# The last four rounds of a software-pipelined kernel, written out in an order of their own

**Profile.** One profiled execution on the slowest core, in us unless ns is written; L12 is line 12 of the kernel. 1 busy time (PEld: TensorE's weight loads), 2 busy tenths in 40 slices (PEclk: granted clock), 3 DMA queues, 4 the chain that ended last, 5 costly groups with the idle time before them and its releaser, 6 DMA issues.

```text
span 1779.0 us, 28293 instructions
## 1 busy us (share of the span) xinstructions
PE 1592.2 (89%) x8584; PEld 1312.5 (74%) x8584; DVE 1269.6 (71%) x4575; ACT 910.2 (51%) x1943; POOL 650.6 (37%) x1005
## 2 busy tenths in 40 slices
PE   6899999998499999987969999999999999999665
PEld 3677787786389999873647878778877877887454
DVE  3467767766237776224578899999999999997751
ACT  2444444443143222226757766677876667764231
POOL 1122222322201010005545556666656656552111
PEclk9899999999599999998989999999999999999886
DMA  9993000000696575636210000000000000000000
GB/s 251 289 290 104 13 18 13 13 13 13 216 306 222 173 208 176 182 120 243 66 34 8 14 20 19 20 14 7 20 19 20 20 14 9 7 14 14 6 6 12
DMA packets 145478, 143.48 MB, mean 81 GB/s; under 512 B 22587, under 2 KB 128524, under 8 KB 145073
## 3 DMA queue, kind: packets, MB, share of 16 engines
q1 hardware_dynamic: 128321, 119.78, 22.1%
q10 hardware_dynamic: 13936, 13.50, 2.3%
q0 software_dynamic: 3072, 8.39, 1.5%
HBM read 87.71 MB, written 53.94 MB: 80 GB/s over the span
## 4 chain that ended last, share of the span: by engine, by line
PE 27%; DVE 20%; issue 3%; ACT 2%; POOL 2%; DMA 0%; POOLq 0%; DVEq 0%; ACTq 0%
PE E_pK L2363 6%; PE E_pK L2322 3%; PE E_pS L2432 2%; DVE E_wk L1853 2%; PE E_pY L2481 2%; DVE E_ex L1785 2%; PE E_pU L2471 2%; PE E_pY L2307 2%; DVE E_st L1718 2%; PE E_pU L2441 2%; PE E_pY L2450 2%; DVE E_m L1846 2%; PE E_pY L2373 1%; PE E_pY L2322 1%; PE E_pT L2301 1%
## 5 line engine op out<-in xcount | busy, mean ns | idle before, releaser
L1294 ACT ACTIVATE F_uT<-F_puT,F_b 128x128 f32<-128x128 f32 x312 | 88.2, 372 | 202.5 <-PE F_puT L1351 142.2
L1351 PEld LDWEIGHTS F_puT<-F_hT,F_W 128*128 128x128 f32 x1248 | 148.7, 197 | 9.8 <-DVE F_hT L1089 7.8
L1351 PE MATMUL F_puT<-F_hT,F_W 128*128 128x128 f32 x1248 | 150.5, 280 | 5.3 <-DVE F_hT L1089 5.3
L1602 POOL TENSOR_SCALAR E_var<-E_mv 128x2 f32<-128x2 f32 x80 | 44.7, 558 | 284.5 <-DVE E_mv L1722 283.0
L1364 PE MATMUL F_py<-C_W,F_uT 128*128 x624 | 141.2, 379 | 0.6 <-DVE C_shared L1101 0.6
L2471 PE MATMUL E_pU<-E_xT,E_W 128*128 128x256 f32 x512 | 123.4, 397 | 6.9 <-ACT E_xT L2197 3.5
L1364 PEld LDWEIGHTS F_py<-C_W,F_uT 128*128 128x128 f32 x624 | 115.5, 190 | 15.1 <-issue 1.0
L2373 PE MATMUL E_pY<-E_Wcv,E_hid 128*128 128x256 f32 x512 | 116.6, 381 | 8.6 <-issue 8.0
L2471 PEld LDWEIGHTS E_pU<-E_xT,E_W 128*128 128x128 f32 x512 | 100.3, 198 | 25.6 <-ACT E_xT L2197 7.1
L2363 PE MATMUL E_pK<-E_cmix,E_Wck 128*128 128x256 f32 x512 | 116.0, 381 | 0.0
L2481 PE MATMUL E_pY<-E_W,E_hid 128*128 128x256 f32 x512 | 115.5, 379 | 0.1
(11 more groups left out here) (436 smaller groups left out, 4130.6 us busy)
## 6 DMA issues: line engine op xcount, KB each, us to landing
F_W<-in_L_ffn_W SPq DMA_DIRECT2D x39, 1024.0 KB, 6.0
sorted_x<-zero SPq DMA_DIRECT2D x8, 4096.0 KB, 31.6
C_W<-in_L_ffn_W ACTq DMA_DIRECT2D x8, 1024.0 KB, 7.3
F_xs<-sorted_x SPq DMA_DIRECT2D x39, 128.0 KB, 2.7
F_b<-in_L_ffn_b SPq DMA_DIRECT2D x39, 128.0 KB, 3.1
sorted_y<-C_shared ACTq DMA_DIRECT2D x39, 128.0 KB, 2.9
context_film<-E_W SPq DMA_DIRECT2D x8, 512.0 KB
out<-E_tB SPq DMA_DIRECT2D x16, 256.0 KB, 2.2
```

Of the source, the lines that this page charges most:

```text
L1294: last = nc.scalar.activation(uT[:, i % 2, f, :], p_uT[:, i % 2, half, (f % 4) * P:(f % 4 + 1) * P], ACT.Gelu, bias=b1[:, i % 2, f:f + 1])
L1351: last = nc.tensor.matmul(p_uT[:, i % 2, half, (f % 4) * P:(f % 4 + 1) * P], W1[:, i % WB, kb, f * P:(f + 1) * P], hT[:, i % 2, kb, :], st ...
```

**Old kernel.**

- median of 3 executions: 1784.23 us (1783.98 to 1785.11)
- the profiled execution: 1780.74 us, its span 1779.0 us
- TensorE matmul busy, whole span: 1592.2 us (89%)
- VectorE busy, whole span: 1269.6 us (71%)
- ScalarE busy, whole span: 910.2 us (51%)
- GpSimd busy, whole span: 650.6 us (37%)
- granted TensorE clock, whole span: 0.951

**Reference program.**

```python
x = x + rr * vv                    # channel mix: Wck (256x1024), squared relu, Wcv (1024x256), gate by Wcr
# state-space layer, here cut to what matters
scores = einsum(x @ Wq, context @ Wk)              # 4 heads, 77 keys a batch in use
attn_mean = mean over heads of softmax(top 32 of scores)
c_t = (attn_mean @ V) * text_mask
u = layernorm(x) * (1 + gate * scale_in) + gate * shift_in      # "film", from c_t
y = irfft(rfft(u) * Kf) + u * D_skip               # as matmuls with a Fourier matrix
y = y * (1 + gate * scale_out) + gate * shift_out
xt = x + y
xt = xt + gelu(layernorm(xt) @ W1 + b1) @ W2 + b2  # W1 256x1024, W2 1024x256
x = x + layernorm(xt)
# output layer
out = x + clip((layernorm(x) @ sign(W).T) * scale + bias, -100, 100)
```

**Change tried.** The loop ends after round 15 on every engine. Behind it each engine has a written-out list of the pieces that were rounds 16 to 19. The instructions are the same, on the same engines; their order is another, in which the pieces of batches 13, 14 and 15 alternate. What the token mixer used until round 15 (the buffers mix, mixB, hD, aa, bb, pp, diff, val, gate, ex4, num and the PSUM banks p_K and p_S) becomes a second home for results of batches 12 to 15, and waits on a batch before give way to waits on the mixer's last use of that place. Two waits are new in all rounds: the statistics of two norms wait until the batch before has been read by GpSimd. The core of the diff:

```diff
...
+        E12, E13, E14, E15 = B - 4, B - 3, B - 2, B - 1
+        wide_S = p_S[:].rearrange("p a (q d) -> p (a q) d", q=2)
+        wide_K = p_K[:].rearrange("p q d -> p (q d)").rearrange("p (a f) -> p a f", a=2)
+
+        def u_of(j):
+            return mix[:, j - E14] if j >= E14 else u[:]
+
+        def fo_of(j):
+            return {E14: mix[:, 2], E15: mixB[:, 1, 1]}[j] if j >= E14 else fo[:]
+
+        def hE_of(j):
+            return mixB[:, 1, 0] if j == E15 else hE[:, j % 2]
+
+        def hET_of(j):
+            return num[:] if j == E15 else xT[:]
+
+        def xb_of(p):
+            return mixB[:, 0, p - E13] if p >= E13 else xb[:]
+
+        def ob_of(p):
+            return (aa, bb, pp, diff)[p - E12][:] if p >= E12 else ob
+
+        def h6_of(p):
+            return hD[:, p % 2] if p >= E12 else n3[:]
+
+        def h6T_of(p):
+            return (val, gate)[p % 2][:] if p >= E12 else xT[:]
+
+        def hid_of(i):
+            return ex4[:].rearrange("p a k q -> p (a k) q") if i in (E13, E15) else hid[:]
+
+        def scores_bank(j):
+            return wide_K if j == E15 else p_S
+
+        def average_bank(j):
+            return p_S[:, 0] if j >= E14 else p_T[:, 0, :]
+
+        def forward_bank(i):
+            return wide_S if i == E15 else p_U[:]
+
+        def inverse_bank(i):
+            return p_K[:, 0:2] if i >= E13 else p_Y[:]
+
+        def network_bank(i):
+            return p_U[:, 0:2] if i == E15 else p_Y[:]
+
+        def turn_6_bank(p):
+            return p_K[:, 2:4] if p >= E12 else p_T[:]
+
+        def project_bank(p):
+            return p_K[:, 2:4] if p >= E12 else p_U[:, 2:4]
...
+            def rstd_4(p):
+                rstd(f["ag4"], L4, f["rs4"], p, (f["x"],))
+
+            def rstd_6(p):
+                rstd(f["ag6"], L6, f["rs6"], p, (f["h6"],))
+
+            def rstd_3(i):
+                rstd(e["ag3"], L3, e["rs3"], i, (e["n3"],))
+                add_b2(i)
+
+            rstd_4(E12)
+            add_norm_bias(E13)
+            add_norm_bias(E14)
+            rstd(e["agE"], LE, e["rsE"], E15, (e["h"],))
+            twice(LE, v2E, rsE, e["rsE2"], E15, (e["n1"],))
+            rstd_3(E13)
+            add_norm_bias(E15)
+            rstd_6(E12)
+            rstd_3(E14)
+            rstd_4(E13)
+            rstd_3(E15)
+            rstd_6(E13)
+            rstd_4(E14)
+            rstd_6(E14)
+            rstd_4(E15)
+            rstd_6(E15)
...
@@ -1912,24 +1994,27 @@
             def scale_out(i):
                 dve.wait_ge(e["yp"], i + 1)
                 dve.wait_ge(e["fo1"], i + 1)
-                v.tensor_tensor(fo[:], p_Y[:], fo[:], ALU.mult).then_inc(e["Yr"], 1)
+                fo = fo_of(i)
+                v.tensor_tensor(fo, inverse_bank(i), fo, ALU.mult).then_inc(e["Yr"], 1)
                 dve.wait_ge(e["Yr"], i + 1)
                 dve.wait_ge(e["hs"], 2 * i + 2)
-                v.tensor_tensor(fo[:], fo[:], hE[:, i % 2], ALU.add).then_inc(e["xt"], 1)
+                v.tensor_tensor(fo, fo, hE_of(i), ALU.add).then_inc(e["xt"], 1)
...
-            for n in range(B + 4):
+            for n in range(B):
                 t, c, j, i, p = n, n - 1, n - 2, n - 3, n - 4
                 if n == 1:
                     dve.wait_ge(d["init"], 10)
@@ -2026,6 +2115,50 @@
                 if 0 <= c < B:
                     keys(c)
 
+            film(E13, 1)
+            add_network(E12)
+            add_channel_mix(E15)
+            spectrum(E13)
+            scores(E14)
+            take(E14, 0)
+            take(E14, 1)
+            take(E14, 2)
+            finish(E15)
+            stats_E(E15)
+            scale_out(E13)
+            take(E14, 3)
+            keys(E15)
+            average(E14)
+            scores(E15)
+            take(E15, 0)
+            take(E15, 1)
+            take(E15, 2)
+            film(E14, 0)
+            take(E15, 3)
+            film(E14, 1)
+            average(E15)
+            spectrum(E14)
+            film(E15, 0)
+            film(E15, 1)
+            scale_out(E14)
+            norm_out(E12)
+            spectrum(E15)
+            add_network(E13)
+            scale_out(E15)
+            norm_out(E13)
+            output(E12)
+            bounded(E12)
+            add_network(E14)
+            norm_out(E14)
+            output(E13)
+            bounded(E13)
+            add_network(E15)
+            norm_out(E15)
+            output(E14)
+            bounded(E14)
+            output(E15)
+            bounded(E15)
+
...
@@ -2291,6 +2447,49 @@
                 if 0 <= j < B:
                     film(j, 1)
 
+            channel_mixes_A(E15)
+            n_E(E14)
+            channel_mixes_B(E15)
+            rectify(E15, 0, 0)
+            rectify(E15, 0, 1)
+            square(E15, 0)
+            rectify(E15, 1, 0)
+            rectify(E15, 1, 1)
+            square(E15, 1)
+            gate_channel(E15)
+            exps_E(E14)
+            h_E(E15)
+            turned_E(E15)
+            n_E(E15)
+            queries(E15)
+            n_3(E13)
+            turned_3(E13)
+            average(E14)
+            exps_E(E15)
+            film(E14, 0)
+            gelu(E13, 0)
+            gelu(E13, 1)
+            film(E14, 1)
+            average(E15)
+            film(E15, 0)
+            film(E15, 1)
+            n_3(E14)
+            turned_3(E14)
+            h_6(E12)
+            gelu(E14, 0)
+            turned_6(E12)
+            n_3(E15)
+            gelu(E14, 1)
+            h_6(E13)
+            turned_3(E15)
+            gelu(E15, 0)
+            gelu(E15, 1)
+            turned_6(E13)
+            h_6(E14)
+            turned_6(E14)
+            h_6(E15)
...
+                    pe.wait_ge(e["sc"], B)
+                elif i == E15:
+                    pe.wait_ge(e["Yr"], E14 + 1)
+                else:
+                    latest(pe, (z["gate2"], n - 1), (d["gate"], n), (f["xf"], n - 4))
                 for a in range(2):
                     for part in range(2):
-                        last = te.matmul(p_Y[:, a, :], inv[:, part, :], tA[:, 2 * a + part, :],
+                        last = te.matmul(inverse_bank(i)[:, a, :], inv[:, part, :], tA[:, 2 * a + part, :],
                                          start=part == 0, stop=part == 1)
                 last.then_inc(e["yp"], 1)
 
             def turn_3(n, i):
                 pe.wait_ge(e["n3"], i + 1)
-                latest(pe, (f["h6T"], n - 4), (z["cB"], n - 1))
...
                                      start=fb == 0, stop=fb == FB - 1)
                 if end == FB:
                     last.then_inc(e["ffp"], 1)
 
             def turn_6(n, p):
                 pe.wait_ge(f["h6"], p + 1)
-                latest(pe, (z["cB"], n - 1), (e["qT"], n - 2), (e["amT"], n - 3), (e["n3T"], n - 4))
-                turn(n3).then_inc(f["T6"], 1)
+                if p == E12:
+                    pe.wait_ge(e["sc"], B)
+                elif p > E12:
+                    pe.wait_ge(f["z"], p)
+                else:
+                    latest(pe, (z["cB"], n - 1), (e["qT"], n - 2), (e["amT"], n - 3), (e["n3T"], n - 4))
+                turn(h6_of(p), turn_6_bank(p)).then_inc(f["T6"], 1)
...
-            for n in range(B + 4):
+            for n in range(B):
...
@@ -2569,6 +2811,52 @@
                 if 0 <= j < B:
                     film(j, 1)
 
+            turn_2(B, E15)
+            scores(E14)
+            forward(E13)
+            channel(B, E15, 0)
+            channel(B, E15, 1)
+            receptance(B, E15)
+            channel_out(B, E15, 0, 0, FB)
+            channel_out(B, E15, 1, 0, FB)
+            inverse(B, E13)
+            turn_E(B, E15)
+            queries_keys(E15)
+            scores(E15)
+            turn_3(B, E13)
+            turn_average(B, E14)
+            hidden(E13, 0)
+            film(E14, 0)
+            hidden(E13, 1)
+            film(E14, 1)
+            forward(E14)
+            turn_average(B, E15)
+            film(E15, 0)
+            network(B, E13, 0, 0, FB)
+            film(E15, 1)
+            inverse(B, E14)
+            forward(E15)
+            network(B, E13, 1, 0, FB)
+            turn_3(B, E14)
+            hidden(E14, 0)
+            turn_6(B, E12)
+            inverse(B, E15)
+            hidden(E14, 1)
+            project(B, E12)
+            turn_3(B, E15)
+            network(B, E14, 0, 0, FB)
+            hidden(E15, 0)
+            network(B, E14, 1, 0, FB)
+            hidden(E15, 1)
+            turn_6(B, E13)
+            network(B, E15, 0, 0, FB)
+            network(B, E15, 1, 0, FB)
+            project(B, E13)
+            turn_6(B, E14)
+            project(B, E14)
+            turn_6(B, E15)
...
```

(24 more changed lines are left out.)

154 lines of the change are left out of this document (106 added, 48 removed).

**Effect.** The edit saved 1.1% of the run time.

| | before | changed |
|---|---|---|
| same chip, median | 1783.98 us (1778.02 to 1785.11, 5 executions) | 1761.84 us (1754.83 to 1780.35, 5 executions) |
| ratio, 95% interval | | 0.9892 (0.9862 to 0.9922) |
| again, on another occasion | 1786.59 us (7 executions) | 1762.99 us (6 executions), ratio 0.9848 (0.9800 to 0.9897) |
| profiled execution, its span | 1780.74 us, 1779.0 us | 1780.35 us, 1778.5 us |

The account below looks back on a forecast made before the run. VectorE's nearly unbroken file through batch 15's scale-out was taken as the bound: 1612 us start + 85 work + 30 idle + 23 end = 1750 us of span, about 1755 us, range 1743 to 1768.

Parts of the forecast that it names:

- the sum: Whole span: 1612 + 85 + 30 + 23 = 1750 us, 29 less than before, giving about 1755 us.
- 24 us to the start of the written-out part: Start of the count: VectorE's new list was followed from 1612 us of the span.
- 85 of VectorE work: VectorE's work still ahead of the end: 91.5 - 6.1 = 85.4 us.
- 23 for the end: Last network matmul to end of span: 23 us of dependent norm, projection and store that doesn't shrink.
- The idle term: VectorE idle in the channel mix and behind batch 15's scale-out, put at 30 us.
- one unbroken file: VectorE's list through batch 15's scale-out: nearly all of its 85.4 us of work would run without a break.
- this debt of TensorE's: Behind VectorE's file, TensorE still owes about half of batch 14's network layer and all of 15's; 17 or 14 us a batch.
- The way to the other side: Fixed lists block one another, TensorE stays at 1.2 GHz throughout, kernel ends at about 1810 us; slower: chance 0.05.

Follow-up runs that it names:

- three moves: Changed kernel with batch 13's output, batch 12's norm and batch 15's average moved in VectorE's list: tail 159.6 us, kernel 1748.25 us, ratio 0.9836.

**Why the prediction was right, and which of its terms was too small.**

**The main cause.** The kernel got faster because the search, average, film and spectrum of batch 15 now run while batch 14 is still under way. In the profiles the scale-out of batch 15 comes 115.8 us behind the mixer's last reciprocal instead of 143.8. From that reciprocal to the end (the tail) the kernel takes 170.7 us instead of 191.3, 20.6 less. In the part of it that the new order fills, up to the residual add of batch 15's network, VectorE does the same 85 us of work and idles 38.5 us instead of 58.5. With the attention of batch 15 put back behind batch 14's film and spectrum, the tail took 181.9 us, although two other inefficiencies, worth 3.3 and 4.4 us by themselves, had been taken out of that kernel. If they are worth as much there, it would have taken about 189.6 us with them, an estimate: nearly all of the gain is gone.

**The forecast and the sum.** The forecast was a gain of 29 us, to 1755, with a range of 1743 to 1768. Measured were 1761.84 us against 1783.98, 22.1 less, with a ratio of 0.9892 (0.9862 to 0.9922), by which the gain is 19 us (14 to 25). The direction was right and the time within the range; the gain was forecast too large. Counted from the reciprocal, the sum was 24 us to the start of the written-out part, 85 of VectorE work, 30 of VectorE idle and 23 for the end. Measured were 24.3, 84.6, 38.5 and 23.35. The idle term was 8.5 us too small, and the other three were right.

**The step that failed.** The prediction called VectorE's work, through the scale-out of batch 15, nearly all "one unbroken file", and put the 30 us of idle time into the channel mix and behind that scale-out. Measured were 0.7 us in the channel mix, where VectorE worked on batches 13 and 14, and 18.7 behind the scale-out, 19.3 together instead of 30. The other 19.2 us lay in the file, for which the sum had nothing: 8.1 waiting for the film's matmuls, 5.6 for those of batch 15's scale-out, 3.4 for the keys of batches 14 and 15, the rest small waits and pauses. So the sum came as near as it did because two errors worked against each other, 11 us too much in the one place and 19 too little in the other; that part is luck.

Nor is the file the bound throughout. With three of the four turns of batch 15's search left out, 9.3 us of VectorE's list, the tail fell by only 0.2 us, and VectorE waited 15.5 us for the film's matmuls instead of 7.1. In the middle of the tail the bound is TensorE's list at the low clock, in which one half of hidden layer 13 stands ahead of each film half of batch 14. VectorE became the bound there only when waits had been removed: with three moves in VectorE's list the tail was 159.6 us, the chain stayed on VectorE for 24 us on end, and 21 added matmuls, which kept the clock at 1.00 there, moved the film of 14 by only 0.1 us.

**What the idle time consisted of.** It was waits that the order of fixed lists makes. Each of these prices is what one edit gives by itself; the 30 us had room for some such waits already, and they don't add to 8.5:

- VectorE stood before the projection and output of batch 13, while batch 15's network was done. With that output moved behind batch 15's residual add, the stretch from batch 14's scale-out to that add shrank by 3.3 us.
- GpSimd's list had a norm of batch 12 ahead of one of batch 14 which was ready first. With the two swapped, the same stretch took 46.6 us instead of 51.0, 4.4 less.
- TensorE's clock. TensorE idled 4.1 us while the residual, the norm and the turn of batch 15 went through VectorE, GpSimd and ScalarE. Behind that gap the granted clock was 0.50 (1.2 GHz) for about 13 us, and it fell again for 4 us behind a wait of 2.7 us for ScalarE. The two halves of a hidden layer that lay in these two stretches took 5.9 and 5.4 us; a half took 3.5 to 3.7 at clock 1.00. With 29 matmuls of no use in TensorE's gaps the clock stayed at 1.00 and the tail fell by 7.8 us.

**What was given back.** At the scale-out of batch 15 the change was 28.0 us ahead (143.8 to 115.8), at the residual add of 15's network 20.8. Before, TensorE had only network layer 15 left there (24.4 us to the add); now it has a part of layer 14 too (31.6 us, in which TensorE was busy 29.6). The prediction had named this debt of TensorE's. It put it at half of layer 14; the trace has a half of its first product and all of its second there, 48 of its 64 matmuls.

**The way to the other side.** TensorE stuck at its lower level throughout, and 1810 us, did not come. Over the stretch up to the last residual add the mean granted clock was 0.89, against 0.86 before.

**The homes.** With three of the second homes given back, the hidden layers of 13 and 15 and the bank of 15's scores, the tail was 172.6 us, 1.9 more. So these three carry little of the gain. What the other homes are worth, and how much the order would gain without them, was not measured.

**A better version.** With the output of batch 13 behind batch 15's residual add, the norm of batch 12 ahead of batch 15's keys and the average of batch 15 ahead of the film of 14, the kernel took 1748.25 us beside 1779.79 of the kernel before, 0.9836 (0.9803 to 0.9870).

**What to carry to other kernels.**

When fixed lists on several engines are interleaved by hand, read each engine's list against the times at which its inputs were ready: one item ahead of another that was ready first cost 4.4 us here on the engine with the least work, and 3.3 us in VectorE's list at the end. An engine that looks full may only be next to the bound: leave part of its work out and see whether the end moves, before the sum is built on it. Say of idle time where it will lie, and check it there: a lump can come out nearly right with its parts wrong. And when the spans of two profiles are to be compared, find a mark that both share ahead of the change and count from there.

**What the hardware showed that wasn't expected.**

The stretch ahead of the change has two speeds. This is the window from 600 to 700 us, in the expert layer, in the kernel before and in the changed one:

```profile
600.00:700.00 100.00, 97.66 (x741) 90.77 (x740) 74.46 (x301) 28.27 (x100) 9.49 (x24) 1.00 0.64 186
```

```profile
600.00:700.00 100.00, 98.42 (x701) 92.49 (x701) 63.77 (x256) 25.90 (x92) 7.88 (x20) 0.92 0.56 161
```

TensorE was as busy in both (97.7 and 98.4 us of 100), and still the granted clock was 0.92 in the second, with 40 fewer matmuls done. In the version with three moves it was 1.00 again, with 747 matmuls. The level of 0.92 is a mean: in the changed kernel's profile the clock fell to 0.50 for about 7 us once in each turn of that layer's loop, with TensorE busy all the while. Each time it fell in the last third of a group of 64 small matmuls (first line), and the group behind it ran slow (second line):

```profile
637.67 4.27 PE L1386 MATMUL F_pk<-X 64*128 64x32 f32 x64
641.87 6.56 PE L1351 MATMUL F_puT<-F_hT,F_W 128*128 128x128 f32 x32
```

In the kernel before, the same groups took 3.78 and 3.84 us with the clock at 1.00, and a turn of the loop took 41.2 us instead of 44.4. Of the fourteen profiled executions five had 0.92 or 0.93 there, and their last reciprocal lay at 1596.8 to 1607.8 us; nine had 0.98 or more, and it lay at 1583.4 to 1592.1. The expert layer's code is the same in all fourteen. This is probably most of the spread from 1754.83 to 1780.35 us among executions of the changed kernel, of which only the longest has a profile, and it is as large as the gain. Why the clock fell in those groups in some executions and not in others wasn't tried. The page of the Trainium skill "TensorE: Matmul & The Clock Gate" says, in "What's actually happening", that how many matmuls run slow varies from run to run of one kernel; the traces agree that it varies (0.92 and 1.00), though they show this in the middle of a busy stretch and not at a start.

A second point is small. In the changed kernel ScalarE loaded its table for gelu inside the chain, between the film of batch 14 and the first gelu of batch 13:

```profile
1678.68 1.28 ACT L2357 ACT_TABLE_LOAD   x1
```

The Trainium skill, page "ScalarE: Activation LUTs", section "What ACT_TABLE_LOAD costs", gives about 1283 ns for the load; the trace agrees, with 1.28 us. No run here moved it.
